# Moving the key transposes and their copy ahead in a software-pipelined local attention

## The diff under test

TensorE transposes the keys right behind the queries instead of behind the feed-forward products, and VectorE copies them out ahead of the sums of squares instead of behind the copy of the context. In the shared bank the order inside a step is turned round: the keys come first, and the product with the values (`weigh`), now behind the first transpose of the probabilities, waits for this step's key copy, while the key transposes wait for the context of the step before only.

```diff
@@ turn_keys
                 pe.wait_ge(k_roped, u + 1)
                 if begun(i - 4) >= 1:
                     pe.wait_ge(v_copied, begun(i - 4))
-                if begun(i - 5) >= 1:
-                    pe.wait_ge(context_copied, begun(i - 5))
+                if begun(i - 6) >= 1:
+                    pe.wait_ge(context_copied, begun(i - 6))
@@ weigh
                 pe.wait_ge(v_copied, begun(i - 4))
-                pe.wait_ge(kT_copied, begun(i - 3))
+                pe.wait_ge(kT_copied, begun(i - 2))
@@ TensorE's list
                 if (u := unit_at(i - 2)) is not None:
                     turn_queries(i, u)
+                if (u := unit_at(i - 2)) is not None:
+                    turn_keys(i, u)
+                if (u := unit_at(i - 4)) is not None:
+                    turn_probs(i, u, 0)
                 if (u := unit_at(i - 5)) is not None:
                     weigh(i, u)
-                if (u := unit_at(i - 4)) is not None:
-                    turn_probs(i, u, 0)
                 beside.reach(reached[i][1])
                 if (f := forward_at(i, 3)) is not None:
                     up(f)
                 if (f := forward_at(i, 2)) is not None:
                     up_gate(f)
-                if (u := unit_at(i - 2)) is not None:
-                    turn_keys(i, u)
                 if (f := forward_at(i, 0)) is not None:
                     project_out(i, 2 * f + 1)
@@ VectorE's list
                 if (f := forward_at(i, 1)) is not None:
                     fold_variances(f)
+                if (u := unit_at(i - 2)) is not None:
+                    copy_keys(u)
                 if (u := unit_at(i)) is not None:
                     sum_squares(u, 0)
                     sum_squares(u, 1)
@@
                     find_maxima(u)
                 if (u := unit_at(i - 5)) is not None:
                     copy_context(u)
-                if (u := unit_at(i - 2)) is not None:
-                    copy_keys(u)
                 if i in event_of:
                     measure(i)
```

## What the kernel has to compute

```python
def attn_layer(x, Wqkv, qs, ksc, Wo):
    q, k, v = split(x @ Wqkv)                      # 16 heads of 64
    q, k = l2norm(q) * qs, l2norm(k) * ksc
    q = q * cos * scale + rotate_half(q) * sin * scale
    k = k * cos * inv + rotate_half(k) * sin * inv
    # each window of 32 queries sees its own and the previous window's keys
    out = local_attention(q, k, v)
    return out @ Wo

def ffn_layer(x, g, bln, W1, b1, W2, b2):
    a, gate = split((layernorm(x) * g + bln) @ W1 + b1)
    return a * gelu(gate) @ W2 + b2
```

## The kernel as it stood

| | |
|---|---|
| median time of 3 runs | 1373.09 us (1367.33 to 1375.23) |
| profiled execution | 1371.58 us, span of its slowest core 1369.7 us |
| spans of the 8 cores | 1346.2 to 1369.7 us |
| PE busy, whole span | 1033.8 us (75%) |
| DVE busy | 928.6 us (68%) |
| ACT busy | 733.9 us (54%) |
| POOL busy | 633.8 us (46%) |
| key copies (L1064), 48 of them | 91.9 to 791.5 us after the start |
| granted clock of PE, 300 to 580 us | 0.90 |

### Its profile

How to read it: one execution, slowest core, us unless ns; L and a number is a source line. 1 busy time by engine, 2 the same in 40 slices (tenths; PEclk the granted TensorE clock), 3 DMA queues, 4 the chain that set the end, 5 groups by cost and what they waited for, 6 DMA issues and landing times. The chain is left out here.

```text
span 1369.7 us, 22456 instructions; the slowest of 8 cores (1346.2 to 1369.7 us)
## 1 busy us (share of the span) xinstructions
PE 1033.8 (75%) x7518; PEld 668.9 (49%) x7518; DVE 928.6 (68%) x2256; ACT 733.9 (54%) x1955; POOL 633.8 (46%) x506
## 2 busy tenths in 40 slices
PE   5368778878788878788787875877777775888765
PEld 2134546566555545565665564333333333635533
DVE  3667767777884886677777952699999996132112
ACT  1237665675766686547657653555555554244222
POOL 0445645554561574355545610188888886000000
PEclk9678997999998998889998995656665666678776
DMA  4013110311211030102110103300000000000000
GB/s 143 0 41 97 35 42 11 104 40 38 86 36 53 1 124 24 42 10 92 39 35 20 43 29 99 99 1 1 1 1 1 1 1 0 1 1 1 0 0 5
DMA packets 15809, 47.91 MB, mean 35 GB/s; under 512 B 2768, under 2 KB 3280, under 8 KB 14672
## 3 DMA queue, kind: packets, MB, share of 16 engines
q1 hardware_dynamic: 15696, 46.48, 10.9%
HBM read 28.25 MB, written 0.13 MB: 21 GB/s over the span
## 5 line engine op out<-in xcount | busy, mean ns | idle before, releaser
L1214 POOL TENSOR_TENSOR slabs<-slabs 128x384 f32<-128x384 f32 x96 | 94.4, 1004 | 222.2 <-DVE slabs L1040 222.2
L2162 POOL TENSOR_SCALAR slabs<-slabs 128x512 f32<-128x512 f32 x64 | 127.6, 1994 | 68.5 <-DVE slabs L2131 68.5
L981 ACT ACTIVATE slabs<-slabs 128x96 f32<-128x96 f32 x384 | 138.0, 361 | 13.5 <-DVE slabs L1115 13.3
L93 POOL TENSOR_TENSOR slabs<-slabs,constants 128x4 f32<-128x4 f32 (+3 forms) x22 | 19.9, 904 | 268.3 <-DVE slabs L2805 115.9
L1227 POOL TENSOR_TENSOR slabs<-slabs 128x512 f32<-128x512 f32 x96 | 122.1, 1300 | 27.2 <-DVE slabs L1093 11.9
L1227 POOL TENSOR_TENSOR slabs<-slabs,weights 128x512 f32<-128x512 f32 x96 | 122.2, 1302 | 20.5 <-DVE slabs L1101 20.5
L1973 PE MATMUL psum<-constants,slabs 128*128 128x128 f32 x288 | 69.5, 391 | 78.1 <-POOL slabs L2165 75.5
L2131 DVE MAX8 slabs<-annex 128x8 f32<-128x272 f32 x256 | 106.0, 482 | 0.0
L1973 PEld LDWEIGHTS psum<-constants,slabs 128*128 128x128 f32 x288 | 46.0, 196 | 115.3 <-POOL slabs L2165 107.2
L939 ACT ACTIVATE slabs<-psum 128x512 f32<-128x512 f32 x96 | 56.2, 594 | 54.8 <-PE psum L767 54.6
L2136 DVE MATCH_REPLACE8 annex<-slabs,annex 128x272 f32<-128x272 f32 x192 | 85.3, 479 | 0.0
(11 more groups left out here) (459 smaller groups left out, 2670.7 us busy)
## 6 DMA issues: line engine op xcount, KB each, us to landing
slabs<-slabs SPq DMA_DIRECT2D x48, 192.0 KB, 2.6
slabs<-F1A SPq DMA_DIRECT2D x3, 2176.0 KB, 9.5
annex<-F1A SPq DMA_DIRECT2D x3, 2176.0 KB, 9.0
slabs<-slabs SPq DMA_DIRECT2D x48, 128.0 KB, 2.4
slabs<-S SPq DMA_DIRECT2D x4, 645.0 KB, 11.9
slabs<-slabs SPq DMA_DIRECT2D x36, 64.0 KB, 2.1
weights<-M SPq DMA_DIRECT2D x1, 2048.0 KB, 11.6
slabs<-F1F SPq DMA_DIRECT2D x3, 580.5 KB, 4.3
```

Source lines behind the costliest of these rows:

```text
L981: last = nc.scalar.activation(probs[u % 2][n // 4][:, n % 4, :], masked[:, n, :], ACT.Exp, bias=shifts[:, n:n + 1], accum_out=denom[:, n:n ...
L1214: nc.gpsimd.tensor_tensor(own, own, scale, ALU.mult).then_inc(probs_ready, 1)
L2162: nc.gpsimd.tensor_scalar(kept[n % 2], scores[slot], tops[:, slot, TOPK - 1:TOPK], None, ALU.is_ge).then_inc(kept_ready, 1)
```

## Timing with the edit

Change in run time: +2.9%.

The changed kernel takes 1411.36 us (median of 4 runs, 1408.46 to 1413.36), the kernel before 1372.32 us in the same comparison: a ratio of 1.0287 (95% interval 1.0249 to 1.0325). It is slower by 39 us, outside the range of the prediction.

What follows compares the result with a forecast made beforehand. The prediction took waits between four engines in lockstep in the local attention steps, not one busy engine, to set the pace. It summed 1373 - 20 + 9 = 1362 us, with a range of 1345 to 1381 us.

Steps and rivals of the forecast that it cites:

- a plain step: Local attention step without the feed-forward chain: loop closes through GpSimd, whose rope multiplications hide VectorE's wait; claimed to keep its length.
- the sums of squares back by the wait for the transposes and the copy: VectorE in local attention steps: sums of squares, then ScalarE's roots and exponentials, move back 0.81 + 0.69 = 1.5 us.
- the 30.4 us of before: VectorE's key copies waiting on transposes, 30.4 us in 33 of 48; most of these waits return at the new place.
- the output projection and the down product start sooner: Steps with the feed-forward chain: 0.8 to 1 us each in about four steps per layer, six layers, about 20 us gained.
- late exponentials: Steps where the reciprocal already waits for the exponentials: a cost, within about 9 us set jointly with the scores.
- scores behind the second transpose of the probabilities: Scores now follow the second transpose of the probabilities: a cost, within about 9 us set jointly with the later exponentials.
- The rival that the prediction named: Delayed sums of squares reach the next reciprocal in about 24 more steps: 36 us lost against 20 gained, 1389 us.

## Looking back

### Why the prediction was wrong

**The main cause.** The change took 39 us more, not 11 us less. It puts waits in front of other work: VectorE now stands for the transposed keys ahead of the sums of squares, on which ScalarE's roots and exponentials hang, and the product with the values now stands behind the key copy. That costs twice. Some 14 to 17 us are these waits themselves: with six matmuls that nothing reads added to each of 36 steps of both kernels, which brought both to a granted clock of 0.94 in the local attention, the changed kernel took 1383.9 us and the kernel before 1365.3 and 1367.9 us. The other 22 to 25 us go by TensorE's clock: without the added matmuls the changed kernel took 1411.4 us, so the added work took 27 us off it, and it took nothing measurable off the kernel before. The local attention of the changed kernel ran at 0.86 of full clock, that of the kernel before at 0.90, and the same 5355 matmuls kept TensorE busy for 599.0 instead of 565.4 us. The split is an estimate: it rests on two runs of the kernel before with the added matmuls (taken by ratios to the unchanged kernel before, the difference is 14 us, by the times 17), and takes the added matmuls to cost both kernels the same.

**How the clock fell.** A step is counted here from the addition of the mask in it to the next one; the eight units of a layer come to it in steps 3 to 10. These are four stretches of layer 0: steps 3 to 5, step 6, step 7 and step 8 (start and end, length, then busy time of PE, PEld, DVE, ACT, POOL, then PE's granted clock). First the kernel before:

```profile
95.70:130.48 34.78, 25.18 (x194) 13.72 (x193) 27.95 (x44) 25.48 (x81) 19.77 (x16) 0.85 0.27 72
130.48:140.19 9.71, 7.83 (x89) 4.80 (x88) 8.83 (x15) 6.63 (x26) 8.19 (x7) 1.00 0.28 85
140.19:151.06 10.87, 7.97 (x104) 6.08 (x102) 9.98 (x19) 7.03 (x27) 6.97 (x6) 1.00 0.13 38
151.06:160.61 9.55, 8.17 (x92) 4.79 (x92) 7.71 (x14) 8.36 (x26) 8.71 (x7) 1.00 0.14 43
```

The changed kernel:

```profile
94.92:132.82 37.90, 29.49 (x193) 15.69 (x192) 25.41 (x45) 25.64 (x80) 19.31 (x16) 0.73 0.22 77
132.82:142.53 9.71, 7.76 (x85) 4.82 (x83) 8.89 (x15) 6.25 (x25) 8.20 (x7) 0.81 0.14 43
142.53:157.77 15.24, 13.84 (x109) 8.46 (x108) 8.87 (x19) 7.70 (x28) 6.95 (x6) 0.78 0.09 27
157.77:170.24 12.47, 9.45 (x92) 6.08 (x92) 7.68 (x14) 8.47 (x26) 8.19 (x7) 0.86 0.11 33
```

The changed kernel with the sums of squares put back ahead of the key copy:

```profile
94.43:129.24 34.81, 24.45 (x195) 12.70 (x193) 27.97 (x45) 25.95 (x81) 19.79 (x16) 0.90 0.27 85
129.24:138.95 9.71, 7.14 (x87) 4.55 (x87) 9.05 (x16) 6.22 (x24) 8.20 (x7) 1.00 0.12 38
138.95:149.83 10.88, 8.66 (x105) 6.32 (x103) 10.21 (x19) 7.24 (x28) 6.99 (x6) 1.00 0.13 38
149.83:162.29 12.46, 9.44 (x92) 6.05 (x92) 7.69 (x14) 8.47 (x26) 8.19 (x7) 0.86 0.11 33
```

Steps 3 to 5 hold nearly the same work in all three. Where the sums of squares are late they take 37.90 us, and the clock is at 0.73; where they aren't, 34.8 us, at 0.85 to 0.90. With late sums and the added matmuls they take 36.57 us, at 0.91. In step 6 the length is the same everywhere, 9.71 us, since GpSimd's work (busy 8.2 us of it) sets it and hides the slower TensorE; in step 7, which gives TensorE the output projection as well, it can't, and the changed kernel loses 4.37 us there. Projections that took 592 ns each at full clock (2.4 GHz) took 1061 ns in this step, at the lower level (1.2 GHz). With the sums put back, though, the lower clock only comes later: step 8 takes 12.46 us at 0.86, and over all six layers the clock was 0.86 as in the changed kernel. So the late sums cost their 10 us as a wait, and putting them back doesn't restore the clock. What TensorE did just before the clock fell can be read from the timeline of step 6 of the changed kernel:

```profile
136.05 1.15 PE L836 MATMUL psum<-slabs 96*64 96x64 f32 x32 [0.22 <-DVE weights L1064]
...
138.78 0.94 PE L821 MATMUL psum<-constants,slabs 128*96 128x128 f32 x4 [1.58 <-ACT slabs L972]
...
139.65 1.56 PE L810 MATMUL psum<-weights,slabs 64*64 64x96 f32 x32
```

The granted clock was 1.00 from 126.00 to 138.70 us and 0.50 from 139.60 to 148.40 us. Before it fell TensorE stood 1.58 us for ScalarE's copy of the probabilities, as it had stood 1.69 us in step 5, and the scores that follow took 1.56 us instead of 0.89 us. The Trainium skill (TensorE: Matmul & The Clock Gate, "What's actually happening") says that the throttled state is the default and that activity releases it. By that, more work on TensorE can be faster than less, and the runs agree: the added matmuls raised the clock from 0.86 to 0.94 and took off 27 us. The kernel before stands at times, too (1.54 us in its step 6), without a fall there, and with a second place for the transposed probabilities, so that ScalarE's copy needn't wait for the product with the values, the long steps 7 went from layers 0 and 4 but came to layers 1 and 5; just which wait tips the clock in which step isn't settled.

**Point by point.** The lengths of the steps, summed over six layers (the last kind, with the passage to the next layer, over five), worked out from the starts of the mask additions in four traces ("filled" is with the six added matmuls):

| step | before | changed | before, filled | changed, filled | filled, difference |
|---|---|---|---|---|---|
| 3 | 77.8 | 86.9 | 74.9 | 87.8 | +12.8 |
| 4 | 71.6 | 79.9 | 72.7 | 79.3 | +6.6 |
| 5 | 74.6 | 77.1 | 69.7 | 72.9 | +3.2 |
| 6 | 59.1 | 59.7 | 60.0 | 59.1 | -0.8 |
| 7 | 68.3 | 78.3 | 70.1 | 65.7 | -4.4 |
| 8 | 52.6 | 61.9 | 54.8 | 62.5 | +7.7 |
| 9 | 84.9 | 85.3 | 86.3 | 76.3 | -10.1 |
| 10 to next layer | 215.1 | 219.7 | 209.7 | 211.6 | +2.0 |

- The prediction let a plain step keep its length, since GpSimd's stretch would cover the wait. Right for the step that it was read from, step 6: 59.1 and 59.7 us. It failed as a statement about the others. The prediction took one step as the type of all, but in others, as in steps 3 and 4 of layer 0, the exponentials, not GpSimd, end last: the reciprocal already waited for them in the kernel before (0.71 us in step 4 of layer 0), so a delay of the sums of squares of 1.45 us made the step 1.45 us longer. Over the whole span that wait grew from 25.0 us in 13 steps to 39.6 us in 20.
- It moved the sums of squares back by the wait for the transposes and the copy, 1.5 us. The size was right in a step at full clock (1.45 us in step 4 of layer 0). But the wait in it isn't fixed: VectorE takes its list in order, so it stands until TensorE has done the projections, the queries and the keys. Over 48 copies it came to 70.8 us, up to 5.80 us at the lower clock, where the prediction expected about the 30.4 us of before. The Trainium skill (TensorE: Matmul & The Clock Gate, "Architectural detail: the array is 16× 32×32, not 1× 128×128") calls the queues of ScalarE and VectorE strictly first in, first out, and the trace agrees: in step 7 of layer 0 ScalarE had the first squares done at 147.55 us, and VectorE began their sum only behind the key copy, at 150.47 us. With the sums of squares taken ahead of the copy, VectorE waited for the transposes only 9.7 us in all, and the kernel took 1400.8 us.
- It let the output projection and the down product start sooner, worth about 20 us. For the output projection, which lies in steps 7 and 9, the mechanism is there: VectorE's residual waited 11.6 us for it in all instead of 18.6 us (with the added matmuls in both, 4.8 instead of 18.7 us), and with the added matmuls these steps are 14.5 us shorter. Without them step 7 is 10 us longer and step 9 gains nothing, so at the lower clock all of it was lost. For the down product no gain shows: TensorE waited before it (L891) for VectorE's gated product (L1140) 31.9 us in 24 steps instead of 19.9 us in 19, and steps 3 and 5, which carry it from the second layer on, are 12.8 and 3.2 us longer with the added matmuls.
- Against the gain it set about 9 us, for late exponentials and for scores behind the second transpose of the probabilities. This is the term that was most mis-sized among the waits: with the added matmuls the steps that got longer add 32 us. The scores stood behind that transpose in the kernel before as well; what is new is what the transpose waits for. The prediction left out that ScalarE's copy of the probabilities may only overwrite what the product with the values has read. That product now waits for this step's key copy, so the copy waited 36.4 us in 18 steps, where it had waited for it in none. In step 8 of layer 0 of the changed kernel with the added matmuls the copy starts 4.48 us after the mask, 2.63 us in the kernel before. Freed of that wait by a second place for the copied probabilities, the changed kernel took 1398.7 us, and with the sums of squares put back as well 1390.4 us.
- TensorE's clock was no term of the prediction's sum at all, though the profile before showed 0.90 in this stretch. It is more than half of the net loss, by the estimate above 22 to 25 of 39 us.
- The rival that the prediction named, a delay through roots and exponentials to the next reciprocal, was the right one for a part of the waits. It was sized at 24 steps and without the clock, which gave 1389 us, 22 us short of the measured time.

Step 3 of layer 1 grew most, from 15.93 to 21.16 us, and stayed at 21.18 us with the added matmuls (16.10 us in the kernel before with them). The traces of the two kernels with the added matmuls show how. Before this step TensorE stood 3.49 us for VectorE's residual (L1053), where in the filled kernel before it stood 2.09 us. The scores behind it then took 1.56 instead of 0.89 us, and the 16 matmuls of the recurrent network (L1401) took 3.98 instead of 2.26 us, so the projections began 4.30 us after the mask instead of 1.84 us. Another 1.5 us came with the key copy, which VectorE now takes ahead of its gated product (L1143): the down product waited 3.52 instead of 1.98 us for it. So the mean clock of 0.94 hides a step in which the changed kernel still pays for the lower level, and some 2.5 of the 14 to 17 us called waits are clock.

With the sums of squares put back, the second place for the probabilities and the added matmuls together the kernel took about 1371 us, the kernel before with the added matmuls alone 1366.6 us in the middle of its two runs; these last 5 us stay unexplained.

### What to carry to other kernels

Before an instruction is moved ahead in an in-order list, ask for each kind of step, not for one, what stands behind it in that list and whether that is on the path; a copy whose producer has just been started is a wait put in front of everything after it. Where TensorE's granted clock stands below 1.00 in a stretch, as it did here at 0.90, its clock belongs in the sum: an order that makes TensorE stand more often may be paid for again in slower matmuls. A few matmuls that nothing reads are a cheap probe for it, if they are run in both kernels.

### What the hardware showed that was not expected

Adding work to the most loaded engine made the changed kernel faster by 27 us, 1411.4 to 1383.9 us, with the granted clock of the local attention up from 0.86 to 0.94, while the kernel before, whose clock rose from 0.90 to 0.94 with the same edit, gained nothing (1367.8 us, then 1365.3 and 1367.9 us). So a higher clock isn't worth the same in every order. The likely reading is that in the kernel before TensorE's time was mostly covered by other engines' work, as in step 6 above, where GpSimd's 8.2 us hid the lower clock; no run here tests it apart from the cost of the added matmuls.
